# Negated maxima in parts on GpSimd from the second group on, and extra TensorE multiplies in group 0

**Trace summary.** The page is one execution under the profiler, slowest core; times in us unless marked ns, Lnnn a source line. Parts: engine busy times, 40 slices in busy tenths (PEclk is TensorE's granted clock), DMA queues, the critical chain, the costliest instruction groups (busy, mean ns, idle before and its releaser), DMA issues.

```text
span 520.9 us, 9427 instructions; the slowest of 8 cores (509.6 to 520.9 us)
## 1 busy us (share of the span) xinstructions
PE 449.4 (86%) x3556; PEld 256.4 (49%) x3556; DVE 340.8 (65%) x812; ACT 265.3 (51%) x421; POOL 80.3 (15%) x123
## 2 busy tenths in 40 slices
PE   0774689999999999999999798989989986988787
PEld 0443324343433434343433236779867863655477
DVE  2684787689988888889989025563444567693233
ACT  2472223357566576667567674540544334466232
POOL 9200020014150413314130210200000000000000
PEclk9996565599998899999999899999989998897569
DMA  6223212002111020302100000000000000000000
GB/s 163 96 82 105 52 38 68 2 1 61 30 44 48 22 68 1 84 7 60 30 3 1 2 1 2 0 1 0 1 0 2 2 0 0 1 2 3 1 0 22
DMA packets 16847, 14.41 MB, mean 28 GB/s; under 512 B 4034, under 2 KB 14722, under 8 KB 16802
## 3 DMA queue, kind: packets, MB, share of 16 engines
q1 hardware_dynamic: 15490, 13.34, 8.8%
q10 hardware_dynamic: 1312, 0.46, 0.3%
HBM read 11.24 MB, written 2.36 MB: 26 GB/s over the span
## 4 chain that ended last, share of the span: by engine, by line
PE 59%; DVE 24%; ACT 5%; DMA 5%; issue 5%; SPq 2%; ACTq 0%; DVEq 0%
PE PS L1547 16%; DVE mx L1025 16%; PE PS L1461 11%; PE PS L1420 6%; PE PS L1445 4%; PE PS L1400 2%; DMA w_qkv_a<-in_w_qkv_a 2%; PE PS L1469 2%; PE PS L1620 2%; PE PS L1716 2%; DMA scratch_a<-attn_mem 2%; PE PS L1650 2%; PE PS L1513 2%; PE PS L1696 2%; PE PS L1425 2%
## 5 line engine op out<-in xcount | busy, mean ns | idle before, releaser
L1025 DVE TENSOR_REDUCE mx<-PS 128x1 f32<-128x512 f32 (+3 forms) x320 | 185.3, 630 | 38.2 <-PE PS L1400 26.9
L753 ACT ACTIVATE work<-PS 128x1024 f32<-128x1024 f32 (+1 forms) x192 | 146.2, 814 | 92.1 <-PE PS L1445 91.3
L1420 PE MATMUL PS<-KT,QT 48*128 48x512 bf16 (+3 forms) x320 | 91.5, 356 | 7.0 <-DVE mx L1025 3.8
L1461 PE MATMUL PS<-work,V 128*32 128x512 f32 (+3 forms) x768 | 87.3, 529 | 0.5 <-POOL work L643 0.3
L1445 PE MATMUL PS<-QT,KT 51*128 51x512 bf16 (+3 forms) x384 | 81.6, 346 | 4.7 <-ACT work L753 3.4
L643 POOL TENSOR_SCALAR_AFFINE_SELECT work<-work 128x512 f32<-128x512 f32 x64 | 40.5, 638 | 236.2 <-ACT work L753 236.2
L1420 PEld LDWEIGHTS PS<-KT,QT 48*128 48x128 bf16 x320 | 25.5, 96 | 81.7 <-DVE mx L1025 68.3
L1400 PE MATMUL PS<-mask_tri,mask_pick 64*128 64x128 bf16 (+1 forms) x384 | 57.6, 260 | 0.0
L1425 PE MATMUL PS<-KT,QT 48*128 48x128 bf16 x256 | 43.3, 238 | 7.3 <-DMA KT<-scratch_a 5.1
L1119 DVE TENSOR_TENSOR h_sb<-gate_sb,PS 128x512 f32<-128x512 f32 (+1 forms) x24 | 14.3, 597 | 34.7 <-ACT gate_sb L784 34.7
L1547 PE MATMUL PS<-xnT_high,w_high 128*128 128x512 f32 (+1 forms) x96 | 36.0, 375 | 0.8 <-DVE xnT_low L976 0.5
(11 more groups left out here) (165 smaller groups left out, 655.2 us busy)
## 6 DMA issues: line engine op xcount, KB each, us to landing
scratch_a<-attn_mem SPq DMA_DIRECT2D x4, 512.0 KB, 4.0
w_piece<-in_w_gate_up SPq DMA_DIRECT2D x8, 256.0 KB, 2.5
QT<-scratch_a SPq DMA_DIRECT2D x14, 96.0 KB
x<-in_x SPq DMA_DIRECT2D x2, 512.0 KB, 8.8
w_piece<-in_w_down SPq DMA_DIRECT2D x4, 256.0 KB, 2.7
QT<-scratch_a SPq DMA_DIRECT2D x14, 64.0 KB
w_qkv_b<-in_w_qkv_b SPq DMA_DIRECT2D x1, 768.0 KB, 6.5
KT<-scratch_a SPq DMA_DIRECT2D x14, 48.0 KB
```

The costliest lines, as they stand in the source:

```text
L753: nc.scalar.activation(PT[:, step % 3, 2 * half:2 * half + 2, off:NT], PS[:, 2 * half:2 * half + 2, off:NT], ACT.Exp, scale=SCALE_A).then_ ...
L1025: nc.vector.tensor_reduce(mx[:, c + half if c else 0, at:at + len(heads), i % CHUNK], PS[:, bank, 0:len(heads) * w].rearrange("p (h k) -> ...
L1420: last = nc.tensor.matmul(PS[:, bank, x0 * w:x0 * w + before], QT[rows, g % 3, i // CHUNK, h // 2, i % CHUNK * P:(i % CHUNK + 1) * P], KT[ ...
L1461: last = nc.tensor.matmul(PS[32 * h:32 * (h + 1), 6, off:NT], V[:, j, g, :], PT[:, step % 3, h, off:NT], start=(j == 0), stop=(j == 4 * c ...
```

**Old kernel.**

| what | value |
|---|---|
| time, three runs | median 519.9 us (518.73 to 520.97) |
| time of the profiled execution | 522.72 us, span of its slowest core 520.9 us |
| spans of the 8 cores | 509.6 to 520.9 us |
| mean granted TensorE clock of the 8 cores | 0.898 to 0.926 |
| PE busy | 449.4 us (86%) |
| DVE busy | 340.8 us (65%) |
| ACT busy | 265.3 us (51%) |
| POOL busy | 80.3 us (15%) |
| chain that ended last | PE 59%, DVE 24%, ACT 5%, DMA 5%, issue 5% |

**Reference program.**

```
x = x + attn_a(layernorm(x))      # x: 2 x 1024 x 256; 32 query heads of 8, 8 key heads, rope, causal
x = x + ffn(layernorm(x))         # silu(gate) * up, 256 -> 1024 -> 256
x = x + attn_b(layernorm(x))      # 16 heads of 16, causal, with biases
x = x + ffn(layernorm(x))

scores = einsum('bhqd,bhkd->bhqk', q, k) / sqrt(hd)      # attn_a
scores = where(causal, scores, -inf)
weight = softmax(scores, axis=-1)
out = einsum('bhqk,bhkd->bqhd', weight, v) @ wo
```

**Patch.** From the second group of heads on, the negation of the maxima and their split into three bf16 parts move from VectorE to GpSimd, as five operations on 128x16 elements for each chunk (VectorE had four); GpSimd does them two S units after the last unit of the chunk. VectorE keeps the merging of the two halves of chunk 1, and all of group 0. TensorE gets matmuls of 128 rows and 512 columns whose results nobody reads, into the PSUM banks that the next real matmul overwrites: 14 ahead of the first S unit, one ahead of each of the 12 S units of chunk 0 in group 0, 14 ahead of the first T half step, and in each further T half step of group 0 two, or eight where chunk 1 begins. The ones in the T half steps stand behind the wait on the exponential of the banks, and ahead of the wait for the loaded maxima.

```
--- before.py
+++ after.py
@@ -77,6 +77,7 @@
                10: [("Y", 0, 2), ("Y", 0, 3)]}
 START_UNITS = 4
 MAX_DELAY = 10000
+NEGATE_AFTER = 2
 
 
 def max_units():
@@ -403,7 +404,7 @@
         qb = sems("qkv_b", "xn_ready xt_ready xnT_ready own_T_ready split_in high low k_out k_done q_out q_done "
                            "v_ready v_read own_x_ready own_x_copied")
         aa = sems("att_a", "early loaded0 loaded1 loaded2 m_loaded s_ready s_reduced st_ready exp_done masked pv_done "
-                           "o_copied ot_ready rden_ready normed neg_step neg_ready mT_ready mT_copied merged negated")
+                           "o_copied ot_ready rden_ready normed neg_step neg_ready mT_ready mT_copied merged negated neg_part")
         ab = sems("att_b", "s_ready s_reduced st_ready exp_done pv_done o_copied ot_ready rden_ready normed neg_step "
                            "neg_ready mT_ready q_max masked cap tile_copied tile_ot tile_rden tile_normed")
         A_LOADED = [aa.loaded0, aa.loaded1, aa.loaded2]
@@ -633,15 +634,55 @@
                 nc.gpsimd.tensor_tensor(w_low[:, piece], w_piece[:, :], w_high[:, piece].bitcast(F32),
                                         ALU.subtract).then_inc(s_in.split_low, 1)
 
-            for g in range(GROUPS_A):
-                for step in DIAGONAL:
-                    off = OFF[step]
-
-                    pool.wait_ge(aa.exp_done, g * (2 * STEPS) + 2 * step + 2)
-                    pool.nop(nofuse=True)
-                    t = PT[:, step % 3, :, off:off + P]
-                    nc.gpsimd.affine_select(out=t, in_=t, compare_op=ALU.is_ge, fill=0.0, base=0,
-                                            pattern=[[0, HG], [1, P]], channel_multiplier=-1).then_inc(aa.masked, 1)
+            def mask_weights(g, step):
+
+                off = OFF[step]
+                pool.wait_ge(aa.exp_done, g * (2 * STEPS) + 2 * step + 2)
+                pool.nop(nofuse=True)
+                t = PT[:, step % 3, :, off:off + P]
+                nc.gpsimd.affine_select(out=t, in_=t, compare_op=ALU.is_ge, fill=0.0, base=0,
+                                        pattern=[[0, HG], [1, P]], channel_multiplier=-1).then_inc(aa.masked, 1)
+
+            def negate_max(g, c):
+
+                n = CHUNKS * g + c
+                m = mx[:, c, :, :].rearrange("p (b a) i -> p b (a i)", b=2)
+                done = 3 * (n - CHUNKS)
+                if c:
+                    pool.wait_ge(aa.merged, g + 1)
+                else:
+                    pool.wait_ge(aa.s_reduced, len(UNITS) * g + len(UNITS_OF_CHUNK[0]))
+
+                pool.wait_ge(aa.mT_ready, n)
+                nc.gpsimd.tensor_tensor(neg_rest[:, :, :], zero_m[:, :, :], m, ALU.subtract).then_inc(aa.negated, 1)
+                pool.wait_ge(aa.negated, n + 1)
+                nc.gpsimd.tensor_copy(neg_m[:, :, 0, :], neg_rest[:, :, :]).then_inc(aa.neg_part, 1)
+                pool.wait_ge(aa.neg_part, done + 1)
+                nc.gpsimd.tensor_tensor(neg_rest[:, :, :], neg_rest[:, :, :], neg_m[:, :, 0, :],
+                                        ALU.subtract).then_inc(aa.neg_part, 1)
+                pool.wait_ge(aa.neg_part, done + 2)
+                nc.gpsimd.tensor_copy(neg_m[:, :, 1, :], neg_rest[:, :, :]).then_inc(aa.neg_part, 1)
+                pool.wait_ge(aa.neg_part, done + 3)
+                nc.gpsimd.tensor_tensor(neg_m[:, :, 2, :], neg_rest[:, :, :], neg_m[:, :, 1, :],
+                                        ALU.subtract).then_inc(aa.neg_ready, 1)
+
+            owed = []
+            for what, g, n in PLAN_A:
+                if what == "S" and g > 0:
+                    for late in owed[:1]:
+                        if late[2] == 0:
+                            negate_max(*late[:2])
+                            owed.pop(0)
+                    owed = [(a, b, left - 1) for a, b, left in owed]
+                    for c in range(CHUNKS):
+                        if n == UNITS_OF_CHUNK[c][-1]:
+                            owed.append((g, c, NEGATE_AFTER))
+                elif what == "M" and owed and owed[0][:2] == (g, n):
+                    negate_max(g, n)
+                    owed.pop(0)
+                elif what == "T" and n % 2 and n // 2 in DIAGONAL:
+                    step = n // 2
+                    mask_weights(g, step)
                     if g < W_GROUPS and step == DIAGONAL[3]:
                         split_weights(W_EACH * g)
                     if 1 <= g <= W_GROUPS and step == DIAGONAL[0]:
@@ -1026,32 +1067,29 @@
                                             PS[:, bank, 0:len(heads) * w].rearrange("p (h k) -> p h k", k=w),
                                             axis=AX_X, op=ALU.max).then_inc(s.s_reduced, 1)
 
-                def negate_max(g, c):
-
-                    n = CHUNKS * g + c
+                def merge_halves(g):
+
+                    wait(dve, s.s_reduced, len(UNITS) * (g + 1))
+                    nc.vector.tensor_tensor(mx[:, 1, :, :], mx[:, 1, :, :], mx[:, 2, :, :],
+                                            ALU.max).then_inc(s.merged, 1)
+
+                def negate_max(c):
+
                     m = mx[:, c, :, :].rearrange("p (b a) i -> p b (a i)", b=2)
                     if c:
-
-                        wait(dve, s.s_reduced, len(UNITS) * (g + 1))
-                        nc.vector.tensor_tensor(mx[:, 1, :, :], mx[:, 1, :, :], mx[:, 2, :, :],
-                                                ALU.max).then_inc(s.merged, 1)
-                        yield
-                        wait(dve, s.merged, g + 1)
+                        wait(dve, s.merged, 1)
                     else:
-                        wait(dve, s.s_reduced, len(UNITS) * g + len(UNITS_OF_CHUNK[0]))
-
-                    wait(dve, s.mT_ready, n)
+                        wait(dve, s.s_reduced, len(UNITS_OF_CHUNK[0]))
+
+                    wait(dve, s.mT_ready, c)
                     nc.vector.tensor_tensor(neg_m[:, :, 0, :], zero_m[:, :, :], m, ALU.subtract).then_inc(s.neg_step, 1)
-                    yield
-                    wait(dve, s.neg_step, 2 * n + 1)
+                    wait(dve, s.neg_step, 2 * c + 1)
                     nc.vector.scalar_tensor_tensor(out=neg_rest[:, :, :], in0=m, scalar=-1.0, in1=neg_m[:, :, 0, :],
                                                    op0=ALU.mult, op1=ALU.subtract).then_inc(s.negated, 1)
-                    yield
-                    wait(dve, s.negated, n + 1)
+                    wait(dve, s.negated, c + 1)
                     nc.vector.tensor_tensor(neg_m[:, :, 1, :], neg_rest[:, :, :], zero_m[:, :, :],
                                             ALU.add).then_inc(s.neg_step, 1)
-                    yield
-                    wait(dve, s.neg_step, 2 * n + 2)
+                    wait(dve, s.neg_step, 2 * c + 2)
                     nc.vector.tensor_tensor(neg_m[:, :, 2, :], neg_rest[:, :, :], neg_m[:, :, 1, :],
                                             ALU.subtract).then_inc(s.neg_ready, 1)
 
@@ -1071,21 +1109,14 @@
                                             ALU.mult).then_inc(s.normed, 1)
 
                 dve.wait_ge(s_in.const, 4)
-                negating = []
                 for what, g, n in PLAN_A:
-                    if what == "M":
-
-                        for step in negating:
-                            pass
-                    elif what == "S":
+                    if what == "S":
                         reduce_unit(g, n)
-                        next(iter(negating), None)
+                        if n == UNITS_OF_CHUNK[1][-1]:
+                            merge_halves(g)
                         for c in range(CHUNKS):
-                            if n == UNITS_OF_CHUNK[c][-1]:
-                                negating = negate_max(g, c)
-                        if g == 0:
-                            for step in negating:
-                                pass
+                            if g == 0 and n == UNITS_OF_CHUNK[c][-1]:
+                                negate_max(c)
                     elif what == "W":
                         copy_attn_T(WO["a"], n, RING[TURN[what, g, n] % len(RING)])
                     elif what == "Y":
@@ -1431,6 +1462,11 @@
                 def scores_T(g, step, half):
                     c, j = CHUNK_STEP[step]
                     off = OFF[step]
+                    if g == 0 and 2 * step + half > 0:
+
+                        wait(pe, s.exp_done, 2 * step + half - 1)
+                        for i in range(8 if j == 0 and half == 0 else 2):
+                            nc.tensor.matmul(PS[:, 2 * half + i % 2, :], KT[:, 0, 0:P], KT[:, 0, 0:NT], start=True, stop=True)
                     if j == 0 and half == 0:
 
                         wait(pe, s.m_loaded, 32 * (CHUNKS * g + c + 1))
@@ -1478,13 +1514,24 @@
                                         ident_b[:, :]).then_inc(s.mT_ready, 1)
 
 
+                def keep_warm(n, banks):
+
+                    for i in range(n):
```

(8 more changed lines are left out.)

**Effect.** New time over old: 1.0141, so slower.

| | before | changed |
|---|---|---|
| time, median | 519.77 us | 527.33 us (525.8 to 529.42) |
| ratio | | 1.0141, 95% interval 1.0099 to 1.0182 |
| profiled execution | 522.72 us | 525.8 us |
| span, median of the 8 cores | 513.6 us | 520.6 us |
| mean granted clock of the cores | 0.898 to 0.926 | 0.945 to 0.957 |

What follows compares the result with a forecast made beforehand. TensorE at half clock was taken to set the pace in group 0 and the start of group 1, later TensorE at full clock. 519.9 less 4.5 (clock) less 4 (negation) gave 511.4 us, range 502 to 521.

Steps and rivals of the forecast that it cites:

- The price of a multiply: One extra 512-column multiply estimated at 0.22 us at full clock; the 66 behind 58 us add 14 us of TensorE.
- The first 26: Of the 92 extra multiplies, these were said to fall into the load wait and a stretch that VectorE sets.
- TensorE at half clock: From 58 to 104 us TensorE sets the pace at 0.50; full clock halves about 41 us of work, returning 20 us.
- 10 at best: Gain from 58 to 104 us in us, with VectorE's work of about 36 us in these 46 us as floor.
- a forecast gain of 4.5 us: Group 0: 10 us at best, less some 3 us for 14 multiplies ahead of the first T step, less late clock rise.
- Moving the negation: Takes VectorE about 1.4 us a chunk off, 20 us over 14 chunks; most becomes idle time, 4 us gained.
- GpSimd was said to have room: GpSimd was claimed to have room for the moved negation; no cost was given for it.
- The way to slower that was named: Clock stays 0.50 through group 0; 66 multiplies cost 28 us, some 10 hidden or returned; about 534 us; chance of slower 0.14.

**Why the prediction was wrong.**

The kernel took 527.3 us, against 519.8 before (ratio 1.0141), where 511.4 was forecast. The main cause: the 92 extra multiplies use all 128 rows of the array, in a stretch whose real multiplies of queries and keys use 64-row halves and overlap in pairs. Each extra one takes its own time and ends that overlap, which costs more than the clock that they bring returns. This is shown: with 92 multiplies of the same width in the same places but on 64 rows, at no higher clock, the second transpose of group 0's maxima came at 79.3 us instead of 85.9, group 0 ended at 115.6 us instead of 128.1, and the kernel took 521.8 us, ratio 1.0034. (Over the executions compared, the median core took 509.6 us instead of 520.2.) With 64 rows two extra multiplies in opposite halves can also share their time; at 512 columns this share of the gain was not separated from the overlap of the real ones.

Step by step:

- The price of a multiply was put at 0.22 us at full clock, 14 us for the 66 behind 58 us. This is the step that failed. Pairs of them took 0.54 us at full clock in the chain that ended last. Among the first score units at full clock the next matmul starts 0.32 us after one, and a unit takes 0.71 to 0.76 us where VectorE needs 0.55 on average. 14 and 8 of them went at half clock, in 6.02 and 3.60 us. To these times comes the lost overlap, which the sum did not have: at half clock a 128-column multiply that holds TensorE 0.22 us put 0.50 us on a unit (0.97 against 0.47).
- The first 26 were taken as hidden. They were not: with the negation on GpSimd and these 26 alone the first transpose came at 57.2 us instead of 54.4. Their full clock was gone after the next wait, in which the clock fell to 0.50 again.
- TensorE at half clock was said to set the pace from 58 to 104 us (it was busy for 41.3 of these 46 us, at a mean clock of 0.54), so that halving 41 us of its work returns 20 us, 10 at best behind VectorE. This holds for the second half only. Up to the second transpose a faster clock shows no gain: at half clock a unit of 512 keys begins 0.47 us after the last one, as the row halves overlap, and a reduction of 512 columns takes VectorE 0.68 us. With the multiplies on 64 rows the mean clock from 58 to 82 us was 0.71 to 0.78 on every core, against 0.50 to 0.64 before, and the second transpose still followed the first by 25.7 us (23.5 before). From the second transpose to the end of group 0 the clock does pay: without extra multiplies a core took 45.1 to 45.3 us at a mean of 0.55 and 37.7 us at 0.78. The changed kernel had 0.92 to 0.96 there and still took 41.0 to 42.2 us, where 64-row multiplies at 0.88 to 0.95 took 35.8 to 38.0.
- So a forecast gain of 4.5 us up to the end of group 0 became a loss of 9.2 us. On 64 rows the same multiplies gained 3.3 us there (115.6 against 118.9): returning the clock was worth about what was forecast, and the price of the way chosen was not.
- Moving the negation was to gain 4 us where TensorE is the fuller engine. This was right for groups 1 to 6: 4.5 us in the changed kernel, 5.7 us with that part alone. VectorE's idle time rose from 18.7 to 29.3 us, as most of the relief was forecast to do.
- GpSimd was said to have room. It has, by its busy share of 18%, but its program is worked through in order. Its last negation stood behind four masks that wait for exponentials; TensorE waited 4.2 us for it on every core, and over the 10 us behind the wait the mean clock was 0.53 to 0.66. This cost was not in the sum, and it took back what the move had gained: 4.0 us in the changed kernel. Moving that one negation back to VectorE, with no extra multiplies, brought the end of the first attention 4.4 us forward and turned a ratio of 1.0085 into 0.9866.
- The way to slower that was named, a clock that stays at half, is not what happened. The mean clock rose from about 0.91 to 0.95. Slower came with it.

The Trainium skill, "TensorE: Matmul & The Clock Gate", in "Part 3: Packing small matmuls — row/col tiling", says that matmuls whose operands lie in distinct row groups run concurrently in the array. The trace agrees: two units in opposite halves begin 0.47 us apart, where one by itself, between 128-row multiplies, takes 0.75 us (0.97 less 0.22).

One thing stays open. With the negation on GpSimd and no multiplies the kernel is about level with the one before by the median core (511.4 against 510.4 us over the executions compared), and still 0.85% slower by the slowest one (520.6 against 516.5). In its profile the slowest core spent 204.5 us behind the first attention and the others 195.5 to 196.3; its clock was 0.50 from 480 to 500 us where another core had 0.83. With the multiplies on 64 rows three cores took 204.4 to 204.6 us there, at 0.50 as well, so its ratio of 1.0034 holds such a part too, while its median core was 2.0 us faster than before (509.6 against 511.6). That points to the clock late in the program; why some kernels have more such cores was not tested.

**What to carry to other kernels.**

Ahead of adding matmuls to hold the clock, look at the distance between the starts of the real ones. If they use parts of the array and overlap, a filler over all rows costs the overlap as well as itself, so it should use the same row groups. And compare the distance with the time of the engine that reads the results: where that engine is slower at half clock already, the clock is worth little. Where it is not, the cores of one run that differ in their clock show what the clock is worth before anything is built. Work moved to an idle engine has to be placed in that engine's program so that no wait of other work stands ahead of it; its busy share says nothing on that.

**What the runs showed of the hardware.**

- Two matmuls in opposite 64-row halves run at the same time, and a 128-row matmul put between such units moved their starts from 0.47 to 0.97 us apart at 0.50, though it held TensorE 0.22 us; on 64 rows it left them at 0.47.
- Behind the first attention most cores take 195.7 us, but some 201 to 204.6. In the profile of before it was core 4, whose clock was 0.50 from 480 to 500 us where core 3 had 0.83; such a core is the slowest of the eight and sets the time (core 4, then core 3):

```profile
480.00:500.00 20.00, 14.87 (x93) 10.01 (x94) 6.26 (x21) 6.15 (x11) 0.00 (x0) 0.50 0.00 1
```

```profile
480.00:500.00 20.00, 15.54 (x111) 13.73 (x110) 7.97 (x23) 7.37 (x17) 0.00 (x0) 0.83 0.01 1
```
